# An expert's value product computed one step early, and attention's value copies split five to three

**Profiler page.** How to read it: one execution, slowest core, us unless ns; L and a number is a source line. 1 busy time by engine, 2 the same in 40 slices (tenths; PEclk the granted TensorE clock), 3 DMA queues, 4 the chain that set the end, 5 groups by cost and what they waited for, 6 DMA issues and landing times. The chain is left out here.

```text
span 412.6 us, 11981 instructions
## 1 busy us (share of the span) xinstructions
PE 380.3 (92%) x4486; PEld 327.4 (79%) x4486; DVE 314.0 (76%) x727; ACT 208.4 (51%) x537; POOL 261.1 (63%) x237
## 2 busy tenths in 40 slices
PE   8858997899999999999999987999999889998896
PEld 5858895788899888888888776867789779897674
DVE  4766878887988888888888887899587486776364
ACT  4527254454654446535545544644255456665453
POOL 8986486888789988788877566645416555531000
PEclk9989999999999999999999999999999999999999
DMA  8841330022011321111000000000030313100054
GB/s 225 323 120 44 98 103 14 2 69 77 12 53 51 89 62 59 53 40 58 21 2 14 11 2 2 2 3 4 2 103 2 102 45 97 53 14 2 0 157 156
DMA packets 11986, 24.18 MB, mean 59 GB/s; under 512 B 1483, under 2 KB 6283, under 8 KB 11931
## 3 DMA queue, kind: packets, MB, share of 16 engines
q1 hardware_dynamic: 11931, 23.43, 18.4%
HBM read 17.00 MB, written 3.21 MB: 49 GB/s over the span
## 5 line engine op out<-in xcount | busy, mean ns | idle before, releaser
L745 ACT COPY probsT<-p_pT 128x392 f32<-128x392 f32 x64 | 28.0, 488 | 71.8 <-PE p_pT L470 71.8
L991 POOL TENSOR_TENSOR patch_cols<-raw_cols,patch_cols 128x768 fp32r<-128x768 f32 x19 | 35.1, 1850 | 14.9 <-ACT patch_cols L684 14.9
L1076 POOL TENSOR_TENSOR small<-small 98x1 f32<-98x1 f32 x32 | 18.1, 564 | 40.0 <-DVE small L953 40.0
L539 PE MATMUL p_s<-w_tok_hi,patch_cols 128*128 128x256 f32 x276 | 42.6, 291 | 0.6 <-ACT w_tok_hi L713 0.3
L906 DVE TENSOR_REDUCE row_max<-p_s 128x16 f32<-128x784 f32 x32 | 31.1, 970 | 12.0 <-PE p_s L450 11.9
L1080 POOL TENSOR_SCALAR xn_all<-h_all,small 98x256 f32<-98x256 f32 x31 | 38.0, 1227 | 3.2
L539 PEld LDWEIGHTS p_s<-w_tok_hi,patch_cols 128*128 128x128 f32 x276 | 38.2, 196 | 2.1 <-issue 1.0
L470 PE MATMUL p_pT<-consts,probs 128*128 128x128 f32 x256 | 34.9, 279 | 3.0 <-issue 3.0
L470 PEld LDWEIGHTS p_pT<-consts,probs 128*128 128x128 f32 x256 | 27.4, 141 | 12.4 <-issue 12.4
L759 ACT ACTIVATE probs<-scores 128x392 f32<-128x392 f32 x64 | 30.9, 532 | 9.7 <-DVE scores L911 9.6
L1020 POOL TENSOR_SCALAR xn<-row_tiles,small 128x256 f32<-128x256 f32 x26 | 32.6, 1254 | 2.7
(11 more groups left out here) (220 smaller groups left out, 1059.5 us busy)
## 6 DMA issues: line engine op xcount, KB each, us to landing
raw_cols<-in_patchesT SPq DMA_DIRECT2D x22, 384.0 KB, 9.4
out_rows<-final SPq DMA_DIRECT2D x8, 392.0 KB
w_e<-in_L_ffn_Wqkv SPq DMA_DIRECT2D x8, 384.0 KB, 3.3
k_blocks<-in_patchesT SPq DMA_DIRECT2D x4, 384.0 KB, 6.9
h_all<-row_tiles SPq DMA_DIRECT2D x13, 98.0 KB
wo_e<-in_L_ffn_Wo SPq DMA_DIRECT2D x8, 128.0 KB, 2.9
k_blocks<-in_L_tok_W SPq DMA_DIRECT2D x2, 384.0 KB, 4.2
k_blocks<-in_L_attn_w_qkv SPq DMA_DIRECT2D x1, 768.0 KB, 9.8
```

The source lines that it names most:

```text
L539: last = nc.tensor.matmul(embed_bank(u), x[:, c * P:(c + 1) * P], w[:, c * D:(c + 1) * D], start=n == 0 and c == 0, stop=n == 2 and c == K ...
L991: nc.gpsimd.tensor_tensor(patch_parts[u % 2][1][:], raw_patches(u), patch_parts[u % 2][0][:].bitcast(F32), ALU.subtract).then_inc(pool_plo, 1)
```

**Timings so far.**

- median of 3 runs: 415.46 us (412.06 to 415.97)
- profiled execution, its own time: 414.39 us
- its span: 412.6 us
- mean granted TensorE clock: 0.996 of full speed
- TensorE busy: 380.3 us (92%)
- VectorE busy: 314.0 us (76%)
- GpSimd busy: 261.1 us (63%)
- ScalarE busy: 208.4 us (51%)
- VectorE's value copies (line 936), 56: 16.1 us, 288 ns of one

**Computes.**

```python
h = _L0_tok_ref(x, L0_tok_W, L0_tok_b)                 # patches @ W + b
h = h + _L0_attn_ref(_layernorm(h), ...)               # qkv, rope, causal softmax, out @ w_proj + b
h = h + _L0_ffn_ref(_layernorm(h), Wr, Wqkv, Wo)

# attention
out = jnp.einsum('bhqk,bkhd->bqhd', attn, V)
# experts: each takes its top k tokens by a sigmoid gate
QKV = jnp.einsum('beki,eij->bekj', Xg, Wqkv)           # Q and K are rotated
A = softmax(where(M, Q K^T / sqrt(HP), -inf))
Xpre = jnp.einsum('bekj,eji->beki', (A V) * topk_vals, Wo)
out = zeros.at[idx].add(Xpre)
```

**Patch.** In attention, ScalarE now makes five of a step's eight value copies and VectorE three; ScalarE's third copy is the first of the second pair, and VectorE's third waits for it. The counts that wait for the values follow. In the experts, the turned values of expert 1 are computed in step 0, behind those of expert 0, into the bank `p_o` of the last product. ScalarE copies them to `vT` at the end of step 0, once TensorE has turned back the values of expert 0, and step 1 has neither.

```diff
--- before.py
+++ after.py
@@ -381,8 +381,8 @@
         def wait_values(eng, n):
 
             late = max(0, n - GP)
-            wait(eng, act_v, 4 * (min(n, GP) + (late + 1) // 2))
-            wait(eng, dve_v, 4 * (late // 2))
+            wait(eng, act_v, 4 * min(n, GP) + 5 * ((late + 1) // 2))
+            wait(eng, dve_v, 3 * (late // 2))
 
         block = ctx.enter_context(nc.Block())
 
@@ -768,7 +768,13 @@
                     for j in range(2):
                         block_of_head(g, j)
                 if exists(g, GROUPS) and i >= 2:
-                    spread_values(g * GP + (i - 2) * 2, 0)
+                    p = g * GP + (i - 2) * 2
+                    wait(act, pe_av, p - 2 * GP + 2)
+                    for k, half, b in ((0, 0, 0), (0, 0, 1), (1, 0, 0), (0, 1, 0), (0, 1, 1)):
+                        wait(act, pe_v, p + k + 1)
+                        nc.scalar.copy(values_place(p + k, half, b),
+                                       view(p_s, TP * b, T, k * 512 + half * HD, [[2 * HD, HPAIRS], [1, HD]])
+                                       ).then_inc(act_v, 1)
                 for u in TURNED.get(t, ()):
                     normal_high(u)
                 if exists(t - 4, PAIRS):
@@ -931,11 +937,12 @@
                     p = g * GP + (i - 2) * 2 + 1
                     wait(dve, pe_v, p + 1)
                     wait(dve, pe_av, p - 2 * GP + 1)
-                    for half in range(2):
-                        for b in range(IMGS):
-                            nc.vector.tensor_copy(values_place(p, half, b),
-                                                  view(p_s, TP * b, T, 512 + half * HD, [[2 * HD, HPAIRS], [1, HD]])
-                                                  ).then_inc(dve_v, 1)
+                    for half, b in ((0, 1), (1, 1), (1, 0)):
+                        if b == 0:
+                            wait(dve, act_v, 4 * GP + 5 * ((p - GP) // 2) + 3)
+                        nc.vector.tensor_copy(values_place(p, half, b),
+                                              view(p_s, TP * b, T, 512 + half * HD, [[2 * HD, HPAIRS], [1, HD]])
+                                              ).then_inc(dve_v, 1)
                 if exists(t, PAIRS):
                     wait(dve, act_exp, 2 * (t + 1))
                     nc.vector.tensor_reduce(row_sum[:], view(probs[t % 2], 0, P, 0, [[TP, HEADS], [1, T]]), AX,
@@ -1300,6 +1307,10 @@
         m_g, a_g, d_g = sem("m_g"), sem("a_g"), sem("d_g")
         block = ctx.enter_context(nc.Block())
 
+        def turned_bank(u):
+
+            return p_o[:, 0:NS] if u == 1 else p_aT[:, 0:NS]
+
         def run(eng, step):
             for t in range(E + 2):
                 step(t, t % 2)
@@ -1341,10 +1352,12 @@
                 last.then_inc(m_qk, 1)
 
             def values_turned(u, j):
+                wait(pe, weights.high_made, u + 1)
+                wait(pe, weights.low_made, u + 1)
                 wait(pe, a_aT, u - 1)
                 for n, (w, x) in enumerate(three_passes((weights.high[j], weights.low[j]), slot_parts)):
                     for c in range(DC):
-                        last = nc.tensor.matmul(p_aT[:, 0:NS], w[:, c * 3 * HP + 2 * HP:(c + 1) * 3 * HP],
+                        last = nc.tensor.matmul(turned_bank(u), w[:, c * 3 * HP + 2 * HP:(c + 1) * 3 * HP],
                                                 x[:, (c * E + u) * NS:(c * E + u + 1) * NS],
                                                 start=n == 0 and c == 0, stop=n == 2 and c == DC - 1)
                 last.then_inc(m_vT, 1)
@@ -1415,8 +1428,10 @@
                     turn_gates(4)
                 if exists(t - 2, E):
                     attend(t - 2)
-                if exists(t, E):
+                if exists(t, E) and t != 1:
                     values_turned(t, j)
+                if t == 0:
+                    values_turned(1, 1)
                 if t == E + 1:
                     turn_gates(5)
                 if exists(t - 2, E):
@@ -1444,6 +1459,11 @@
 
         @block.scalar
         def _(act):
+            def copy_turned(u):
+                wait(act, m_vT, u + 1)
+                wait(act, m_v, u)
+                nc.scalar.copy(vT[:], turned_bank(u)).then_inc(a_vT, 1)
+
             def step(t, j):
                 if t == E:
                     wait(act, m_g, 2)
@@ -1468,10 +1488,8 @@
                 if t == E + 1:
                     wait(act, m_g, 6)
                     turned_gates(nc.scalar.copy, 5).then_inc(a_g, 1)
-                if exists(t, E):
-                    wait(act, m_vT, t + 1)
-                    wait(act, m_v, t)
-                    nc.scalar.copy(vT[:], p_aT[:, 0:NS]).then_inc(a_vT, 1)
+                if exists(t, E) and t != 1:
+                    copy_turned(t)
                 if exists(t - 1, E):
                     wait(act, d_shift, t)
                     wait(act, m_aT, t - 1)
@@ -1483,6 +1501,8 @@
                 if exists(t, E):
                     wait(act, m_v, t + 1)
                     nc.scalar.copy(v[t % 4][:], p_v[0:GS, :]).then_inc(a_v, 1)
+                if t == 0:
+                    copy_turned(1)
 
             run(act, step)
             wait(act, m_g, 8)
```

**Forecast.** VectorE was taken to bound attention steps that embed no tile, TensorE those that do. About 2.4 us from copies and 0 to 0.2 from experts took 415.46 to 412.9 us, range 409.5 to 416.0.

**After the run.** The edit saved 0.94% of the run time.

The kernel after takes 411.29 us (median of 14 runs, 408.88 to 416.95), the kernel before in the same comparison 414.95 us (14 runs). The ratio is 0.9906 with an interval of 0.9881 to 0.9931, so the change saves 3.9 us (0.0094 x 414.95), between 2.9 and 4.9 us. The profiled execution of the kernel after took 411.26 us, with a span of 409.5 us and a mean granted clock of 0.992.

The account below looks back on a forecast made before the run.

Parts of the forecast that it names:

- The price of a copy in a step that embeds no tile: Attention, nine of 14 copy steps: one VectorE copy fewer saves 0.31 us each, 2.8 us, of which 2.4 counted.
- the discount: Attention: only about 2.4 of 2.8 us counted, since in some of the nine steps the copies may not end last.
- Nothing in the five steps that embed a tile: Attention: score matmuls follow the embedding with no idle time noted, so TensorE is the limit and nothing is won.
- ScalarE's fifth copy harmless: Attention: ScalarE's copies end near 262.03 instead of 261.60, still before VectorE's new end near 262.13.
- VectorE's wait for ScalarE's third copy: Attention copies: the third ScalarE copy is done near 261.5, so VectorE's wait for it costs nothing.
- The way to a slower kernel: Attention, 14 steps: late ScalarE inverse sums hold up VectorE's division 0.3 us a step more than saved; ends near 417.5 us.
- The experts: Experts: moved product fits first-step idle time, but the next product still waits for VectorE's cosines; 0 to 0.2 us saved.

**Why the prediction was right, and which of its steps missed.**

The main cause of the 3.9 us is one copy of 0.3 us fewer on VectorE in the steps of attention in which VectorE ends last: at full clock the loop of attention is 3.0 us shorter in the trace (216.19 to 213.15 us, the one step whose clock fell left out). With the new copies alone the kernel took 411.75 us against 415.16 us for the kernel before (ratio 0.9929, interval 0.9898 to 0.9960). With the experts' part alone it took 415.45 us (ratio 1.0009, interval 0.9980 to 1.0037). With the split turned round, ScalarE three and VectorE five, it took 417.87 us (ratio 1.0068, interval 1.0041 to 1.0095).

- The time. The prediction was 412.9 us, 2.5 us saved, in a range of 409.5 to 416.0. The kernel took 411.29 us and saved 3.9 us (interval 2.9 to 4.9). The way and the cause were right, and 2.5 us lies below the interval of the saving. Of the 1.4 us that it says too little, 0.3 are the first term below, 0.4 the second, and the rest stays open.
- The price of a copy in a step that embeds no tile. The prediction said 1.25 / 4 = 0.31 us each in nine of 14 steps, 2.8 us, and counted 2.4 of it, since the copies might not end last in all nine. This term was sized too low. With the split five to three in these nine steps alone, the score matmuls came 2.67 us earlier over the loop, a step whose clock fell left out, and the kernel took 412.25 us (ratio 0.9927, interval 0.9900 to 0.9954). The reason for the discount holds, though: step 3 gained nothing and step 23 only 0.08 us. Other steps gave more than one copy, 0.42 to 0.45 us in three and 0.61 in step 27, so that the mean of 0.30 us meets the price of a copy in part by luck. In step 7 VectorE's work from its copies to the next row maxima became 0.45 us shorter, 0.32 of it the copies; the trace names no reason for the other 0.13.
- Nothing in the five steps that embed a tile. This was the step that failed in substance. It was read from the scores behind one of them, which had no idle time ahead, and said of all five. Behind steps 6, 14 and 18 the scores had 0.16 to 0.17 us of idle time that the change takes away, and these steps, from their scores to the next, became 0.16, 0.11 and 0.15 us shorter (8.12 to 7.96 in step 6). All five together give 0.37 us. With VectorE's share raised to five copies they lose nearly 1.0 us together, 0.22 in step 6, so neither engine was far ahead there. What the 0.17 us waited for is not named by the trace ("issue"), and stays open.
- ScalarE's fifth copy harmless. Right: its copies took 1.48 us and ended at 258.89, VectorE's three at 258.99, and ScalarE's copy of the inverse sums still ended 0.70 us before VectorE's division read it (259.53 against 260.23). VectorE's wait for ScalarE's third copy cost nothing in the nine steps and 0.8 us in all in the five, where ScalarE was busy with an earlier cast. Both of the copies between which that wait stands read partitions 0 to 48 of the second PSUM bank of the scores. The Trainium skill, "PSUM — Partial Sum Buffer", section "PSUM bank collisions raise a hardware error", gives the reason to have it: no two engines may be in the same PSUM bank within the same partitions at the same time. No run here tried it without the wait.
- The way to a slower kernel. The prediction named ScalarE's inverse sums coming late, so that VectorE waits 0.3 us a step more than is saved, and put the end near 417.5 us. That figure doesn't follow from its own terms, since 0.3 us in 14 steps would be 4.2 us and end near 419.7. The 0.70 us above say that the wait did not come.
- The experts. Right, 0 to 0.2 us was said and nothing came: 415.45 us with this part alone. The queries and keys of experts 1 and 2 start when VectorE's cosines end, 5.42 and 5.41 us apart before and 5.43 and 5.43 us after. The product took TensorE's idle time in the first step from 1.40 to 0.57 us and raised it in the second from 0.57 to 1.81.
- The clock was not in the prediction. In both profiles of the whole change the granted clock was 0.80 over the step behind these 1.81 us, part of it at 1.2 GHz, and the step took 8.57 us in place of 7.74. With the experts' part alone the idle time was the same and the clock stayed at 1.00. In step 24 of attention, the profiles of the whole change, of the new copies alone and of the new copies in the nine steps alone have 9.31 to 9.35 us where the kernel before has 7.73. The whole change with 12 matmuls that nothing reads put into the 1.81 us, whose attention is the same code, has 7.71. So 2.4 us (1.58 + 0.83) were given back in the profiled execution of the whole change. How often that falls on the timed runs isn't known place by place. Their mean clocks hardly differ (0.994 for the whole change, 0.993 for the kernel before, whose profile has a clock of 0.83 from 20 to 30 us). And in the runs with a clock of 0.998 and above the whole change has a median of 409.07 us (five runs) and the kernel before one of 412.94 (six), 3.9 us apart again, so the clock does not make the difference.

Still open is a rest of about 0.8 us. At full clock the loop of attention is 3.04 us shorter by its trace, and the copies alone saved 2.9 us, while the whole change saved 3.9 and, timed a second time, 3.6 us (ratio 0.9913, interval 0.9876 to 0.9950). All these intervals overlap. That the two parts together do something that neither does alone finds no place in the traces: behind the loop the whole change wins nothing (from the first queries and keys of the experts to the end 91.9 us before, and 92.7 after, where one step at a lower clock is 0.83 us longer). What does vary is the stretch ahead of the loop's third step, which is the same code in all kernels: it took 57.27 to 62.09 us in the eight profiles. A rest of 0.8 us can be chance in that stretch; no run here shows that it is.

As a check on the price: the Trainium skill, "VectorE: DVE Perf Modes", section "The TRN2 errata — SBUF-src ops pay a fixed extra latency per instruction", has a table by which a copy of 128 elements from PSUM is estimated at (120 + 128) / 0.96 = 258 ns on VectorE and (172 + 128) / 1.2 = 250 ns on ScalarE. The traces have 288 and 259 ns, so the swap is nearly even in busy time, and it pays because VectorE ends last and ScalarE had time to spare.

**What to carry to other kernels.**

When two engines share a row of small copies, the one whose last copy releases the next stage sets the price: move one at a time until both end together, as here at 258.89 and 258.99 us. No run here moved a second one. Read the idle time ahead of the stage in every kind of step, not in one, since steps that look bound by another engine can be nearly even. Moving a matmul into idle time wins nothing when the stage it leaves waits for another engine all the same.

**What the runs showed of the hardware.**

The granted clock fell in one step of several kernels, but not in all that have its code. Step 24 of attention took 9.31 us with the whole change (granted clock 0.82), 9.33 us with the new copies alone and 9.35 us with the new copies only in the nine steps that embed no tile, with 1.07 to 1.09 us of idle time just ahead of its scores. The kernel before had that idle time too (1.08 us) and no fall, and took 7.73 us. The whole change with 12 matmuls added in the experts, whose attention is the same code as without them, also had the idle time (1.08 us) and no fall, and took 7.71 us. Where the fall came, 1.8 to 2.2 us saved ahead of it were followed by a loss of 1.6 us in the same loop, with no instruction of that step changed. A trace after a change should be read for such falls before its time is put down to the change.

The start of the loop's third step lay between 57.27 and 62.09 us in eight profiles with the same code ahead of it. A difference of a few us between two spans should be split by stretches before it is read at all.
